# Moving two PSUM copies of ScalarE behind the next exponential in an attention loop

**Profile.** The page is one execution under the profiler, slowest core; times in us unless marked ns, Lnnn a source line. Parts: engine busy times, 40 slices in busy tenths (PEclk is TensorE's granted clock), DMA queues, the critical chain, the costliest instruction groups (busy, mean ns, idle before and its releaser), DMA issues.

```text
span 271.8 us, 6571 instructions; the slowest of 8 cores (266.5 to 271.8 us)
## 1 busy us (share of the span) xinstructions
PE 237.4 (87%) x1895; PEld 172.8 (64%) x1895; DVE 173.7 (64%) x329; ACT 161.5 (59%) x310; POOL 88.7 (33%) x103
## 2 busy tenths in 40 slices
PE   0097998899999988989989899997899799999995
PEld 0085775555556574545655554654566799999994
DVE  6775377887889964798895396899700457432212
ACT  8375314888887568657786746779835355403321
POOL 7555700113040227011046902028010329533222
PEclk9999999999999999999999998999659799999999
DMA  6998924000110305300004108234140000010001
GB/s 153 266 347 278 368 101 106 11 23 25 22 48 3 118 5 165 119 20 3 2 23 155 34 2 266 79 111 145 30 132 2 0 2 0 2 48 2 2 1 48
DMA packets 12697, 22.21 MB, mean 82 GB/s; under 512 B 3656, under 2 KB 7192, under 8 KB 12664
## 3 DMA queue, kind: packets, MB, share of 16 engines
q1 hardware_dynamic: 11848, 19.57, 23.6%
q0 software_dynamic: 816, 2.23, 2.5%
HBM read 12.08 MB, written 1.74 MB: 51 GB/s over the span
## 4 chain that ended last, share of the span: by engine, by line
PE 72%; ACT 8%; issue 8%; DVE 5%; DMA 5%; ACTq 0%; SPq 0%; POOL 0%; DVEq 0%; POOLq 0%
PE ps L322 25%; PE ps L598 13%; PE ps L566 11%; PE ps L579 8%; PE ps L753 6%; ACT pr L829 4%; DMA wk2r<-wk 3%; DVE nm L1010 3%; PE ps L611 2%; PE ps L522 1%; PE ps L515 1%; DMA qs<-rows 1%; ACT onraw L847 1%; ACT rows L836 1%; PE ps L627 1%
## 5 line engine op out<-in xcount | busy, mean ns | idle before, releaser
L1010 DVE TENSOR_REDUCE nm<-ps 128x1 f32<-128x512 f32 x160 | 101.3, 682 | 25.9 <-PE ps L566 25.2
L829 ACT ACTIVATE pr<-ps 128x512 f32<-128x512 f32 x160 | 86.3, 601 | 24.3 <-PE ps L579 22.5
L579 PE MATMUL ps<-qs,ks 64*128 64x256 f32 x320 | 64.7, 317 | 6.7 <-ACT pr L829 5.5
L566 PE MATMUL ps<-ks,qs 63*128 63x512 f32 x160 | 61.3, 450 | 0.3
L579 PEld LDWEIGHTS ps<-qs,ks 64*128 64x128 f32 x320 | 44.7, 192 | 17.0 <-issue 16.2
L598 PE MATMUL ps<-pr,v 128*17 128x256 f32 x640 | 44.8, 401 | 0.0
L566 PEld LDWEIGHTS ps<-ks,qs 63*128 63x128 f32 x160 | 27.1, 185 | 21.0 <-issue 20.1
L322 PE MATMUL ps<-h,wah 128*128 128x256 f32 x200 | 39.1, 291 | 0.0
L322 PEld LDWEIGHTS ps<-h,wah 128*128 128x128 f32 x200 | 32.0, 198 | 0.8 <-issue 0.7
L927 ACT ACTIVATE gate<-ps,small_sb 128x256 f32<-128x256 f32 x20 | 9.4, 474 | 30.0 <-PE ps L322 30.0
L322 PE MATMUL ps<-h,wal 128*128 128x256 f32 x120 | 26.1, 286 | 0.0
(11 more groups left out here) (126 smaller groups left out, 347.6 us busy)
## 6 DMA issues: line engine op xcount, KB each, us to landing
war<-wa SPq DMA_DIRECT2D x6, 640.0 KB, 5.1
wbr<-wb SPq DMA_DIRECT2D x2, 800.0 KB, 6.6
outs<-onraw SPq DMA_DIRECT2D x8, 128.0 KB, 2.1
qs<-sq POOLq DMA_DIRECT2D x8, 128.0 KB, 2.3
wqk1r<-wqk SPq DMA_DIRECT2D x3, 320.0 KB, 10.1
qs<-sq SPq DMA_DIRECT2D x7, 128.0 KB, 2.4
ks<-sq_v SPq DMA_DIRECT2D x3, 256.0 KB, 5.0
ks<-sq_pr SPq DMA_DIRECT2D x3, 256.0 KB, 3.2
```

The costliest lines, as they stand in the source:

```text
L566: nc.tensor.matmul(ps[:, turn_bank("smax", i, qt), :], qs[rows_of(h, STACK), h // 2, toks], keys_of(p)[0][rows_of(h, STACK), h // 2, :], s ...
L579: ins = nc.tensor.matmul(ps[:, scores_bank(i, pair), (kt % 2) * HALF:(kt % 2) * HALF + HALF], keys_of(p)[0][rows_of(h, ROWS), h // 2, kt * ...
L829: nc.scalar.activation(pr_pairs[pair][:, i % ring, :, :].rearrange("p k n -> p (k n)"), ps[:, scores_bank(i, pair), :], ACT.Exp, scale=SCA ...
L1010: nc.vector.tensor_reduce(nm[:, G % 2, qt, row:row + 1], ps[:, turn_bank("smax", i, qt), :], AX_X, ALU.max, negate=True).then_inc(smax_use ...
```

**Starting point.**

| | before |
|---|---|
| time, median of 3 runs | 278.26 us (278.08 to 278.4) |
| the profiled execution | 273.49 us, span of its slowest core 271.8 us |
| PE busy | 237.4 us (87%) |
| DVE busy | 173.7 us (64%) |
| ACT busy | 161.5 us (59%) |
| exponentials, L829 | x160, 86.3 us, mean 601 ns |
| PE idle before scores (L579), released by L829 | 5.5 us |
| output copies, L847 | x20, 7.7 us, mean 386 ns |
| maxima copies, L836 | x20, median 373 ns |
| chain of waits: PE, ACT, issue, DVE, DMA | 72%, 8%, 8%, 5%, 5% |

**Reference program.**

```python
h1 = _ln(x, n1_g, n1_b)
x = _attn(h1, h1, q1, k1, v1, o1_w, o1_b, heads) + x
h2 = _ln(x, n2_g, n2_b)
x = _attn(h2, context, q2, k2, v2, o2_w, o2_b, heads) + x
h3 = _ln(x, n3_g, n3_b)
proj = h3 @ ff_w1 + ff_b1
a, g = jnp.split(proj, 2, axis=-1)
ff = a * jax.nn.gelu(g, approximate=False) @ ff_w2 + ff_b2
return ff + x

# _attn: sim = q k^T * scale, a = softmax(sim), out = a v, out @ wo + bo
```

**Change tried.** ScalarE copies a group's sums after the exponential of the following half-slot, and the transposed maxima likewise. The order on TensorE, VectorE, GpSimd and the DMA queues stays; the semaphores and what waits for them stay.

```diff
 PV_AT = {0: (10, 10, 14, 14), 1: (10, 10, 14, 14), 2: (10, 10, 14, 14), 3: (10, 10, 13, 13), 4: (9, 9, 11, 11)}
 MAXIMA_AT = 0
+EVAC_BEHIND = 1
...
             for pair in range(2):
                 probabilities(i, pair)
                 for G in range(max(0, i // GH - 1), i // GH):
-                    if 2 * GH * G + pv_at(G % NG)[NT - 1] == 2 * i + pair:
+                    if 2 * GH * G + pv_at(G % NG)[NT - 1] + EVAC_BEHIND == 2 * i + pair:
                         outputs(G)
-                if pair == MAXIMA_AT and maxima_group(i):
+                if pair == MAXIMA_AT + EVAC_BEHIND and maxima_group(i):
                     maxima(maxima_group(i))
                 for q, at in ways(i, pair):
                     next_half(q, at)
```

**Outcome.** Slower: a run takes 5.0% more time than it did.

The kernel after took 289.57 us, median of 4 runs (287.91 to 297.08); the kernel before, with the runs on the same chip, 278.17 us (4 runs). The ratio of the undisturbed runs is 1.0503, with a 95% interval of 1.0402 to 1.0605; the medians hold slower, disturbed runs as well, and their quotient is 1.041. By the ratio the kernel after is some 14 us slower (11.4 us by the medians), where 4 were forecast, and above the stated range.

A forecast was written before the change was run, and what follows sets the result against it. TensorE was taken to bound this part, in a loop with ScalarE over three score banks. 278.26 + 2.8 (new queries) + 2.2 (last groups' transposes) - 0.8 (earlier exponentials) gave about 282.4 us, range 279.8 to 284.4.

The forecast's parts named there:

- all else has half-slots to spare: Readers of late copies outside the new-query places and the last groups' transposes: claimed to have half-slots to spare, no loss counted.
- The new queries: Slots 40 and 60, maxima copied one slot ahead: copy 1.51 us later, about 1.7 us at slot 60; 3.2 together, 2.8 kept.
- The late sums: Transposes of the last group in three phases, two half-slots behind the output copy: 0.95 us later each, 2.8 us, 2.2 kept.
- The gain of 0.8 us: Some 20 output copies taken from ahead of an exponential: it starts only 0.05 us earlier at each, 0.5 to 1 us gained.
- The strongest way to the other side: Some 35 copies give back up to 0.15 us each, VectorE's backlog absorbs five delays: about 276.5 us; faster by over 0.2% 0.07.

**Why the prediction was wrong in size, and what the runs showed.**

**The direction was right, the size was not.** 282.4 us were forecast (278.26, plus 2.8 and 2.2 for two sets of readers, less 0.8), and 289.57 us came: a ratio of 1.0503 (1.0402 to 1.0605). The change lets ScalarE copy two things out of PSUM one exponential later: the sums of a group of four heads (its value products), and the group's transposed row maxima. The main cause of the loss is the late copy of the maxima: it holds its PSUM bank past the bank's next use, and TensorE stands still until it is done. With this copy alone moved, the kernel took 289.56 us, a ratio of 1.0436, some 12 of the 14 us; with the sums' copy alone moved, 281.55 us, 1.0131. The two overlap, as some transposes wait for both.

**The step that failed was "all else has half-slots to spare".** The forecast asked who reads what ScalarE copies, and forgot who writes next where it was copied from. The transposed maxima lie in one of four rotating PSUM banks, and TensorE's fourth use after them takes that bank again; it runs up to three half-slots ahead of ScalarE. With the copy behind one more exponential that use comes first, and TensorE, in order, stops with all scores behind it. The trace after has 4.5 us in seven such waits before maximum products and 3.5 us in three before projections; the trace before has none. With the two copies for new queries spared, the other late maxima alone still cost a ratio of 1.0158 (283.29 us). With TensorE's transposes moved one half-slot later too, so that ScalarE's order stayed and the bank was taken and used again one turn later, those waits vanished and the kernel took 271.98 us, 0.9784 (0.9669 to 0.9900). So a late copy is not what costs; a copy that is late against the bank's next use does. The Trainium skill names the in-order part in "PSUM — Partial Sum Buffer", section "Engine vs sequencer instructions": matmuls start and complete in program order, and ScalarE's queue is strict first in, first out. The trace agrees: in one such place the scores, whose own bank was free once an exponential had ended at 71.71, waited behind the maximum product that stood until 72.11.

**The new queries cost about twice what was kept for them, and the term left out is the clock.** In two places (slots 40 and 60; a slot is one head of one phase) the maxima belong to new queries and are placed by DMA only one slot ahead; the forecast had the copy late there by the exponential put before it, counted 3.2 us and kept 2.8. That mechanism was right, and so was the size of the waiting. At slot 40 the scores started 1.39 us later behind the maxima's transposes than before, where 1.51 was counted. The bank wait that stands there too (0.74 us) is no extra loss: it and the DMA wait behind it (1.11 us, 0.48 before) are two parts of the same lateness. With all maxima late against these two copies spared, the ratios differ by about 7.7 us (1.0436 and 1.0158, each with an interval 3% wide), and the two stretches around the places by 6.0 us, median of eight cores. Of these, 2.6 us are idle time, a little less than was counted. The other 3.4 us are TensorE's busy time, at a mean granted clock of 0.93 instead of 0.96 and 1.00; the sum had no term for it. On some cores the transfer itself was slower at slot 60: in the kernel after it took 2.44 to 2.87 us on three of eight cores, and the scores waited 1.91 to 2.35 us for it; on the other five it took 1.63 to 1.64 us, as on all cores before.

**The late sums were read rightly, and once too few; a second effect of theirs was missed.** Forecast: three transposes of a phase's last group, 0.95 us later each, of which 2.2 us were kept. The trace has 0.96 to 0.97 us at these, and a fourth of 0.96 us in phase 0, for the group before the last. With the sums alone late the kernel lost 3.6 us by the ratio, and not all of it need lie in these waits: the copy of a group's sums then stood right ahead of the maxima's copy at the new queries, and TensorE's wait for the maxima's DMA rose from 1.0 to 2.5 us. With the sums of groups 3 and 4 of a phase left in place, the two groups that are transposed two half-slots later, the loss was gone: 1.0006 (0.9945 to 1.0068).

**The gain of 0.8 us did not come.** The value of a copy out of ScalarE's way was put at 0.05 us in some 20 places. With twelve of the sums' copies moved and nobody held up by them, TensorE waited 5.5 us for exponentials, exactly as before. The next scores stand behind the value products on TensorE and become ready about when the copy had ended anyway: the exponential started 1.68 us after the start of the value products with the copy ahead of it and 1.68 us with the copy behind it.

**The strongest way to the other side did not happen.** It had the exponentials find their scores ready while the copy runs, and VectorE's backlog absorb the delays, for about 276.5 us. The exponentials gained nothing, and the stretches with the new queries became 3.6 and 3.8 us longer on the slowest core. Only the last stretch of attention gave something back: it holds a wait of 1.14 us that the kernel before does not have, and was not longer.

What stays open: why the granted clock fell further at the new queries, since it falls there to a lesser degree also with those two copies in place; why the maxima's transfer was slow on some cores; and why the kernel with both the transposes and the copies later is faster than the kernel before. That kernel puts TensorE's next scores ahead of the transposes. It waits 2.3 us less for exponentials and 2.1 us less for VectorE's maxima, which fits, but the order was not run alone. Putting the copies of that kernel one half-slot behind their transposes raised the ratio from 0.9784 to 1.0716, some 26 us, and made DMA placements late as well, so it does not size the bank wait.

**What to carry to other kernels.**

A copy out of PSUM has two deadlines: its reader, and the next writer of the bank. Before moving one, count for both how many uses lie between, in the order of the engine that waits and with the lead that it has over the copying engine. If the copy has to move, move the producing transposes with it, so that the distance in the bank rotation stays; and put no copy later that feeds a DMA with one slot to spare.

**What the runs showed of the hardware that was not expected.**

A gap on TensorE can cost more than its length: in the two stretches around the new queries 2.6 us of idle time came together with 3.4 us of longer work on the same products. The chain of waits of the kernel after has sets of value products (x16, those of two key tiles) at about half the pace, right behind a gap (55.37) or somewhat behind one (178.01), beside the usual one:

```profile
55.37 1.84 PE ps L599 x16
...
59.83 0.99 PE ps L599 x16
...
178.01 1.91 PE ps L599 x16
```

The granted clock in stretches of 5 us, kernel after (busy time by engine, then PEclk, DMA share, GB/s): 1.00 up to the gaps at 171 to 177 us, then 0.70, which is a mean over its two levels, 2.4 and 1.2 GHz, and near full again at 180.

```profile
170.00:175.00 5.00, 3.58 (x26) 1.63 (x18) 4.63 (x10) 2.00 (x5) 0.00 (x0) 1.00 0.00 0
175.00:180.00 5.00, 3.20 (x24) 1.55 (x24) 1.91 (x4) 1.19 (x2) 0.73 (x1) 0.70 0.81 278
180.00:185.00 5.00, 4.03 (x40) 2.52 (x40) 3.04 (x6) 3.38 (x8) 0.72 (x1) 0.96 0.33 71
```

The mean over a core was 0.939 to 0.953 in the profiled execution of the kernel after, against 0.962 to 0.987 in that of the kernel before. But dips are no mark of the late copies alone. The kernel before has its own at slot 60 (0.67 in 160 to 165 us), behind a gap of 0.52 us, with a set of value products of 1.91 us in it. At slot 40 it has a dip on one of eight cores (0.70), the kernel after on all eight (0.50 to 0.81 in the lowest 5 us), and the kernel with these two copies spared on seven (0.67 to 0.82), though its gap there is 0.48 us as before. In 50 to 55 us all eight cores of the kernel after show one (0.50 to 0.64), where five in the kernel before were at 0.87 to 1.00; but five cores of the fastest kernel, the one with the transposes moved too, show it as well (0.50 to 0.71).

The transfer of a group's maxima landed in 1.64 us at slot 40 and in 2.87 us at slot 60, on the slowest core of the kernel after and with the same size. The large loads of weights were issued 1.3 us behind it at slot 60, and the DMA engines were busy for 0.81 of the 5 us. In the kernel before they followed it by 1.35 us too, and it took 1.63 to 1.64 us on all eight cores. With the sums' copies alone late, which start this transfer 0.26 us later behind the transposes, it took 2.27 to 3.33 us on all eight. So a small shift was followed by a transfer up to twice as long; why was not isolated.
